# A third gather buffer, 16-piece padding copies, and the last residual additions redistributed in an attention and mixture-of-experts block

### Which function is being tuned?

```python
def attn(x):
    q, k, v = x @ Wq.T, x @ Wk.T, x @ Wv.T
    return softmax(q @ k.transpose(0, 2, 1)) / 16 @ v
def ffn(x):                                     # xf: 4096 tokens x 256
    shared = silu(xf @ Sg) * (xf @ Su) @ Sd
    topk_p, topk_i = top_k(softmax(xf @ Wr), 2)
    routed = sum over e of (silu(xf @ Wg[e]) * (xf @ Wu[e]) @ Wd[e]) * c[:, e]
    return routed + shared                      # c holds topk_p at topk_i, else 0
x = x + attn(layernorm(x))
x = x + ffn(layernorm(x))
```

### What was edited?

There are three `cx` buffers in place of two, and SyncE waits for the gates of three quads back. The third quad's gather is issued ahead of the padding copies. The small per-quad tiles form a ring of six in place of four, and the loops over quads are unrolled by six. Each padding copy is described as 16 rows of 8 tiles' lines instead of 128. On VectorE the expert additions of the last three batches move: that of batch 5 stands between the two hidden products of batch 7, that of batch 6 behind them, and that of batch 7 goes to GpSimd behind its sums. The last down product writes four banks, and its rows are added and stored in four parts instead of two.

```diff
+    RING = 6
-        cx = [also("late rows", f"cx{i}", [P, 4, XW]) for i in range(2)]
+        cx = [also("late rows", f"cx{i}", [P, 4, XW]) for i in range(2)] + [sb("cx2", [P, 4, XW])]
...
-        def quads(eng, step, body=2):
+        def quads(eng, step):
             for q in range(7):
-                step(q, q % 4, first=(q == 0))
-            with eng.Fori(0, (QUADS - 8) // body) as u:
-                for q in range(7, 7 + body):
-                    step(body * u + q, q % 4)
-            step(QUADS - 1, (QUADS - 1) % 4, last=True)
+                step(q, q % RING, (q + 1) // 3, first=(q == 0))
+            with eng.Fori(0, (QUADS - 8) // RING) as u:
+                for q in range(7, 7 + RING):
+                    step(RING * u + q, q % RING, RING // 3 * u + (q + 1) // 3)
+            step(QUADS - 1, (QUADS - 1) % RING, QUADS // 3, last=True)
         def down_banks(b):
-            return bank[2:4] if b == B - 1 else bank[4:6] if b == EARLY - 1 else bank[6:8]
+            return bank[4:6] if b == EARLY - 1 else bank[6:8]
...
-                eng.dma_start(rows_by_expert[bass.ds(end, P), :], rows_by_expert[PAD_ROW:PAD_ROW + P, :])\
+                eng.dma_start(rows_by_expert[bass.ds(end, P), :].rearrange("(a b) x -> a (b x)", a=16),
+                              rows_by_expert[PAD_ROW:PAD_ROW + P, :].rearrange("(a b) x -> a (b x)", a=16))\
                     .then_inc(S["zero_fill"], 16)
...
-                if at_least(q, 2):
-                    sp.wait_ge(S["cgate"], q - 1)
+                if at_least(q, 3):
+                    sp.wait_ge(S["cgate"], q - 2)
...
-            load_quad(0, 0)
-            load_quad(1, 1)
+            for q in range(3):
+                load_quad(q, q)
             sp.wait_ge(S["row_end"], 1)
             sp.wait_ge(S["zero_fill"], 32)
             pad_tails(sp, mybir.EngineType.SP, 0)
-            load_quad(2, 0)
             pad_tails(sp, mybir.EngineType.SP, 4)
-            load_quad(3, 1)
+            load_quad(3, 3)
             pad_tails(sp, mybir.EngineType.SP, 8)
...
-            store_last_half(0)
-            store_last_half(1)
+            for j in range(NT):
+                store_last_rows(j)
...
                 g.tensor_tensor(rows[0], rows[0], rows[1], ALU.add).then_inc(S["y_summed"], 1)
+            hold("y_summed", B)
+            pool.wait_ge(S[f"res_in{B - 1}"], 16)
+            last_rows = res[B - 1].rearrange("p j d -> p (j d)")
+            g.tensor_tensor(last_rows, last_rows, rows[0], ALU.add).then_inc(S["y_last"], 1)
...
-            behind = {4: [0, 1], 5: [2, 3], 6: [4, 5, 6, 7]}
+            behind = {4: [0, 1], 5: [2, 3], 6: [4]}
             for b in range(EARLY, B):
                 d_mul(b, 0)
+                if b == B - 1:
+                    add_experts(B - 3)
                 d_mul(b, 1)
                 d_h(b)
+                if b == B - 1:
+                    add_experts(B - 2)
+                    dve.wait_ge(S["y_added"], B - 1)
                 if b > EARLY:
                     dve.wait_ge(S[f"res_in{b - 1}"], 16)
-                    if b == B - 1:
-                        dve.wait_ge(S["y_added"], B - 1)
                     add_shared(b - 1, res[b - 1])
                 for other in behind.get(b, ()):
                     add_experts(other)
-            last_res = res[B - 1].rearrange("p j d -> p (j d)")
-            dve.wait_ge(S["y_added"], B)
-            for m in range(2):
-                dve.wait_ge(S["ddn"], 2 * (B - 1) + m + 1)
-                cols = slice(m * NT * D // 2, (m + 1) * NT * D // 2)
-                v_.tensor_tensor(last_res[:, cols], down_banks(B - 1)[m][:, :], last_res[:, cols], ALU.add)\
+            dve.wait_ge(S["y_last"], 1)
+            for j in range(NT):
+                dve.wait_ge(S["ddn"], 2 * (B - 1) + j + 1)
+                v_.tensor_tensor(res[B - 1][:, j, :], bank[2 + j][:, 0:D], res[B - 1][:, j, :], ALU.add)\
                     .then_inc(S["last_added"], 1)
...
-                    last = product(down_banks(b)[n // 2][:, n % 2 * D:(n % 2 + 1) * D],
+                    last = product(bank[2 + n][:, 0:D] if b == B - 1 else
+                                   down_banks(b)[n // 2][:, n % 2 * D:(n % 2 + 1) * D],
...
-                    if n % 2:
+                    if n % 2 or b == B - 1:
                         last.then_inc(S["ddn"], 1)
...
-            def c_t(q, par):
-                pe.wait_ge(S[f"cx_in{par}"], 32 * (q - par) + 64)
+            def c_t(q, turn, buffer):
+                pe.wait_ge(S[f"cx_in{buffer}"], 64 * turn + 64)
```

More of the change, by code:

```diff
@@ L251, in block_kernel @@
         front_need = sb("front_need", [P, 1], I32)
[L253 to L256, removed]
+        is_best = [sb(f"is_best{i}", [P, 4]) for i in range(RING)]
+        gate_best = [sb(f"gate_best{i}", [P, 4]) for i in range(RING)]
+        gate = [sb(f"gate{i}", [P, 4]) for i in range(RING)]
+        dest = [sb(f"dest{i}", [P, 4], U32) for i in range(RING)]
         row_end = sb("row_end", [1, E], I32)
@@ L275, in block_kernel @@
             we_h we_l we_hi_out we_hi_in
-            cx_in0 cx_in1 ct cxh cxl cgu cs chm cth chh chl cdn cyr c_out0 c_out1 cbest cdest cgate
+            cx_in0 cx_in1 cx_in2 ct cxh cxl cgu cs chm cth chh chl cdn cyr c_out0 c_out1 cbest cdest cgate
             seen_step front_known xn2_half dx_in3 dx_in4 dx_in5 dx_in6 dx_in7 dgu dsi dhm dhh dhl ddn dsum
             res_in0 res_in1 res_in2 res_in3 res_in4 res_in5 res_in6 res_in7
-            y_in0 y_in1 y_in2 y_in3 y_in4 y_in5 y_in6 y_in7 y_added y_summed last_added out_done""".split()
+            y_in0 y_in1 y_in2 y_in3 y_in4 y_in5 y_in6 y_in7 y_added y_summed y_last last_added out_done""".split()
         S = {n: sem(n) for n in names}
@@ L438, in _, with load_quad @@
             load_weights_hi((B - 1) * NT * D, B * NT * D)
-            def load_quad(q, par):
-                if at_least(q, 2):
-                    sp.wait_ge(S["cgate"], q - 1)
+            def load_quad(q, m):
+                if at_least(q, 3):
+                    sp.wait_ge(S["cgate"], q - 2)
                 rows = of_tiles(mybir.EngineType.SP, 0, q)
                 for s in range(4):
-                    sp.dma_start(cx[par][:, s, :], rows_by_expert[bass.ds(rows[s], P), :]).then_inc(S[f"cx_in{par}"], 16)
+                    sp.dma_start(cx[m % 3][:, s, :], rows_by_expert[bass.ds(rows[s], P), :])\
+                        .then_inc(S[f"cx_in{m % 3}"], 16)
             sp.wait_ge(S["front_known"], 1)
@@ L467, in _ @@
             sp.wait_ge(S["scattered1"], 8 * K * NT * B)
-            load_quad(4, 0)
-            load_quad(5, 1)
+            load_quad(4, 4)
+            load_quad(5, 5)
             sp.wait_ge(S["we_l"], B - 1)
@@ L474, in _ @@
             load_residual(3)
[L475 to L478, removed]
+            with sp.Fori(0, (QUADS - 8) // RING) as u:
+                for q in range(7, 7 + RING):
+                    load_quad(RING * u + q, q % RING)
+            load_quad(QUADS - 1, (QUADS - 1) % RING)
             sp.wait_ge(S["x2T_out"], 16 * (B - 3))
@@ L503, in store_final, with store_last_rows @@
                 sp.dma_start(out_v[ORDER[b]], res[b].rearrange("p j d -> p (j d)")).then_inc(S["out_done"], 16)
-            def store_last_half(m):
-                sp.wait_ge(S["last_added"], m + 1)
-                cols = slice(m * NT * D // 2, (m + 1) * NT * D // 2)
-                sp.dma_start(out_v[ORDER[B - 1]][:, cols], res[B - 1].rearrange("p j d -> p (j d)")[:, cols])\
-                    .then_inc(S["out_done"], 16)
+            def store_last_rows(j):
+                sp.wait_ge(S["last_added"], j + 1)
+                sp.dma_start(out_v[ORDER[B - 1]][:, j * D:(j + 1) * D], res[B - 1][:, j, :]).then_inc(S["out_done"], 16)
             sp.wait_ge(S["c_out0"], 32 * QUADS)
@@ L526, in _ @@
                 store_final(b)
-            store_last_half(0)
-            store_last_half(1)
-            sp.wait_ge(S["out_done"], 16 * (B + 1))
+            for j in range(NT):
+                store_last_rows(j)
+            sp.wait_ge(S["out_done"], 16 * (B - 1 + NT))
         @block.gpsimd
@@ L636, in _, with scatter_outputs @@
             scatter(B - 1, 1)
-            def scatter_outputs(q, m, first=False, last=False):
+            def scatter_outputs(q, m, turn, first=False, last=False):
                 for s in range(3 if last else 4):
@@ L644, in scatter_outputs @@
                                          oob_is_err=False).then_inc(S[f"c_out{m % 2}"], 16)
-            quads(pool, scatter_outputs, 4)
+            quads(pool, scatter_outputs)
             for b in range(B):
@@ L847, in c_y, with c_step @@
                                  scale=gate[m][:, s:s + 1]).then_inc(S["cyr"], 1)
-            def c_step(q, m, first=False, last=False):
+            def c_step(q, m, turn, first=False, last=False):
                 c_silu(q, last)
@@ L853, in c_step @@
                 if not first:
-                    c_y(q - 1, (m - 1) % 4)
```

(17 more changed lines are left out.)

### What does the profiler show before the change?

One profiled execution on the slowest core, in us unless ns is written; L12 is line 12 of the kernel. 1 busy time (PEld: TensorE's weight loads), 2 busy tenths in 40 slices (PEclk: granted clock), 3 DMA queues, 4 the chain that ended last, 5 costly groups with the idle time before them and its releaser, 6 DMA issues.

```text
span 383.5 us, 8758 instructions
## 1 busy us (share of the span) xinstructions
PE 368.9 (96%) x2688; PEld 338.1 (88%) x2689; DVE 267.9 (70%) x770; ACT 223.9 (58%) x466; POOL 221.9 (58%) x252
## 2 busy tenths in 40 slices
PE   7899999999999999998999799899999999999994
PEld 7789888898989889896979799899999999788884
DVE  4778697878889697877677856455556554448994
ACT  3773966749383865918354466576676676423311
POOL 3102515766677576646866657567676766628550
PEclk9999999999999999999999999999999999999998
DMA  8998991532707163964575966755665569869982
GB/s 257 387 287 234 306 358 57 209 153 88 272 15 289 55 233 125 336 242 179 181 238 178 320 209 209 247 181 155 185 194 164 178 197 323 287 262 415 413 338 109
DMA packets 44271, 86.89 MB, mean 227 GB/s; under 512 B 6602, under 2 KB 30799, under 8 KB 42449
## 3 DMA queue, kind: packets, MB, share of 16 engines
q1 hardware_dynamic: 36432, 68.28, 52.2%
q0 software_dynamic: 6864, 16.93, 11.7%
q10 hardware_dynamic: 944, 1.32, 1.0%
HBM read 48.19 MB, written 42.40 MB: 236 GB/s over the span
## 4 chain that ended last, share of the span: by engine, by line
PE 74%; DVE 10%; DMA 7%; ACT 3%; issue 3%; SPq 2%; POOL 0%; DVEq 0%; POOLq 0%; ACTq 0%
PE bank L1281 58%; PE bank L1509 4%; DMA cx<-rows_by_expert 4%; PE bank L1288 3%; PE bank L1398 3%; DVE res_early L1242 2%; DMA y_by_token<-cy,dest 2%; PE bank L1535 1%; SPq L446 1%; ACT cy L846 1%; DVE res_middle L1242 1%; PE bank L1328 1%; DMA x<-in_L_attn_x 1%; PE bank L1330 1%; DVE bank L1088 1%
## 5 line engine op out<-in xcount | busy, mean ns | idle before, releaser
L642 POOL DMA_INDIRECT y_by_token<-cy,dest x79 | 77.8, 985 | 39.5 <-ACT cy L846 20.6
L600 POOL DMA_INDIRECT rows_by_expert<-xn,slot x64 | 63.2, 988 | 22.6 <-issue 20.5
L675 ACT ACTIVATE xn<-x,shift,rstd 128x256 f32 (+1 forms) x58 | 30.2, 591 | 38.3 <-POOL shift L583 38.3
L1281 PE MATMUL bank<-we_hi,cxT_hi 128*128 (+1 forms) x158 | 46.3, 293 | 0.3 <-DVE cxT_lo L881 0.3
L1281 PE MATMUL bank<-we_hi,cxT_lo 128*128 (+1 forms) x158 | 44.5, 282 | 0.0
L1281 PE MATMUL bank<-we_lo,cxT_hi 128*128 (+1 forms) x158 | 44.4, 281 | 0.0
L1281 PE MATMUL bank<-v_hi,pT_hi 128*128 128x256 f32 x128 | 37.0, 289 | 0.0
L1281 PE MATMUL bank<-v_lo,pT_hi 128*128 128x256 f32 x128 | 36.3, 283 | 0.0
L1281 PE MATMUL bank<-v_hi,pT_lo 128*128 128x256 f32 x128 | 36.2, 283 | 0.0
L846 ACT ACTIVATE cy<-bank,gate 128x256 f32<-128x256 f32 x79 | 31.0, 475 | 7.3 <-DMA y_by_token<-cy,dest 4.9
L575 POOL TENSOR_SCALAR var_eps<-mean_var 128x4 f32<-128x4 f32 x14 | 3.2, 228 | 53.0 <-DVE mean_var L903 52.8
(11 more groups left out here) (243 smaller groups left out, 1203.5 us busy)
## 6 DMA issues: line engine op xcount, KB each, us to landing
cx<-rows_by_expert SPq DMA_DIRECT2D x80, 130.0 KB
y<-y_by_token SPq DMA_DIRECT2D x16, 512.0 KB, 10.8
we_hi_dram<-we_hi_part SPq DMA_DIRECT2D x7, 768.0 KB, 4.6
x_dram<-x SPq DMA_DIRECT2D x8, 512.0 KB, 2.8
x<-in_L_attn_x SPq DMA_DIRECT2D x7, 512.0 KB, 7.2
x2T_dram<-x2T_a SPq DMA_DIRECT2D x3, 1024.0 KB
we_hi<-we_hi_dram SPq DMA_DIRECT2D x1, 3072.0 KB, 11.2
rows_by_expert<-pads SPq DMA_DIRECT2D x1, 2080.0 KB
```

The source lines that it names most:

```text
L600: g.indirect_dma_start(rows_by_expert, bass.IndirectOffsetOnAxis(ap=slot[par][:, c:c + 1], axis=0), xn2[par][:, c % NT, :], None).then_inc ...
L642: g.indirect_dma_start(y_by_token, bass.IndirectOffsetOnAxis(ap=dest[m][:, s:s + 1], axis=0), cy[m % 2][:, s, :], None, bounds_check=2 * T ...
L675: last = a.activation(dst[:, j, 0:D], src, ACT.Identity, bias=shift[k][:, j:j + 1], scale=rstd[k][:, j:j + 1])
L1281: last = t_.matmul(dst, l, r, start=(n == 0), stop=(n == 3 * len(terms) - 1))
```

### How fast was the old version?

| what | before |
|---|---|
| time, median of 3 (lowest to highest) | 384.66 us (384.52 to 386.19) |
| the profiled execution's own time | 385.28 us |
| its span | 383.5 us |
| TensorE busy | 368.9 us (96%) |
| VectorE busy | 267.9 us (70%) |
| ScalarE busy | 223.9 us (58%) |
| GpSimd busy | 221.9 us (58%) |
| GpSimd's sum of one batch's expert rows, mean | 2.59 us |

### What was predicted before the run?

TensorE was taken to set the time from the expert stage to the end. Gains of 3.1 + 3.3 + 0.3 = 6.7 us, of which 6 was expected, led to 378.7 us, range 376.6 to 382.2.

### Did it help?

Change in run time: -1.4%.

The changed kernel takes 378.78 us (378.53 to 379.19, 4 runs), against 385.12 us (384.52 to 386.19, 4 runs) for the kernel before: a ratio of 0.986, with an interval of 0.982 to 0.990. The profiled execution's own time is 378.77 us, its span 377.0 us, 6.5 us less than before.

A forecast was written before the change was run, and what follows sets the result against it.

The forecast's parts named there:

- gathers, up to the end of batch 6's down product: Expert stage: earlier gathers remove all three TensorE waits for gathered rows, 3.1 us together, the longest 1.6 us.
- the last wait, the clock, and VectorE's lag behind TensorE: Last down product: most of a 2.1 us wait and 1.7 us of low clock go, VectorE finishing about 1 us behind; 3.3 us.
- from the last addition to the end: Kernel end: last addition falls from 0.69 to about 0.4 us on a quarter of the rows, smaller store; 0.3 us gain.
- That the terms add: Whole change: gains of 3.1, 3.3 and 0.3 us were summed to 6.7 us, of which 6 was expected.
- the rest of the change acts on engines with slack: Beyond TensorE's waits, from the expert stage to the end: the change's other parts fall on engines with slack; no size given.
- The strongest way to the other side: GpSimd's added addition, about 2.6 us, delays batch 5's on VectorE; hidden product late, gather gain lost: 385.5 us; no separate chance.

### Why was the prediction right in its sum and wrong in two of its steps?

The forecast was 378.7 us and the kernel takes 378.78. The cause was named rightly: TensorE no longer waits for gathered rows (3.1 us before) and hardly for the last hidden product (0.2 us in place of 2.1), and with the second wait goes a fall of its clock, so that the last down product takes 3.1 us in place of 4.6. With only the end changed the kernel took 380.60 us and with only the gathers changed 382.53, where the kernel before took 383.61 on the same chip.

That the sum came out so close is in part luck. Two of its terms were off, by 1.3 and 1.5 us in opposite directions, as the spans of the profiled executions show (383.5 us before, 377.0 after), and of a sum of 6.7 us the forecast expected 6 without a reason. The gain also hangs on the kernel before, whose time scatters: it is 6.3 us here and 5.0 us on another chip (383.67 to 378.70 us), while the changed kernel's own time hardly moves.

| step | gain forecast | gain measured |
|---|---|---|
| gathers, up to the end of batch 6's down product | 3.1 us | 4.4 us |
| the last wait, the clock, and VectorE's lag behind TensorE | 3.3 us | 3.3 us (1.92 + 1.54 - 0.15) |
| from the last addition to the end | 0.3 us | -1.24 us |

**The gathers.** This step was right in kind and too small: the forecast took the total of the waits, 3.1 us. At the three places of those waits TensorE's lead over the kernel before grew by 1.72, 1.60 and 0.50 us, 3.8 together, because the transposes behind each wait also ran slower, 1.09 us for eight instead of 0.87. Another 0.6 us came between the experts and batch 6's down product, 0.3 of it a wait for the first shared hidden product that also went; where the rest came from stays open. The wait for gathered rows is also no fixed cost: two other executions with the old gathers had 0.7 and 1.0 us of it in place of 3.1. That fits the spread of the kernel before, 381.2 to 386.2 us over its runs, where the changed one stays within 378.5 to 379.2. It is not all of that spread: with only the gathers changed, and no wait for gathered rows in its trace, the kernel still took 381.5 to 383.1 us, the longer times with the lower granted clock.

**That the terms add.** The forecast summed them as if each stood alone. With only the gathers changed, TensorE was 4.5 us ahead at the end of batch 6's down product and gave 1.9 us of that back: it ran into a longer wait for the last hidden product (3.2 us instead of 2.1) and a lower clock (0.50 for all of the last product, which took 5.5 us instead of 4.6). The sum held because the change takes away that wait too. By the medians on one chip the two parts alone gave 1.1 and 3.0 us, and together, with the last batch stored in halves, 5.0; the 0.9 us between lie within the scatter of the runs, so it is the traces that show the loss.

**The last wait and the clock.** The forecast took off most of the wait of 2.1 us and the 1.7 us that the low clock cost, less a lag of VectorE; this step held in size. With 16 matmuls that nobody reads put into the old wait, and the hidden product no sooner behind batch 6's down product, the granted clock stayed at 1.00 and the last down product took 3.1 us (the forecast had 2.9) instead of 4.6. So the pause and not the place in the program lowered the clock. The Trainium skill says in "TensorE: Matmul & The Clock Gate", "What's actually happening", that a gate in front of the array lets through only a part of the pulses of a 2.4 GHz clock. This case's rows agree: 0.50 is 1.2 GHz, and there one 128x256 matmul started 0.21 us behind the other instead of 0.12.

**Behind the last addition.** This is the step that failed: "on a quarter it is about 0.4, and the store is smaller, so 0.3 us more". The last addition did shrink, from 0.69 to 0.41 us, but the time from its end to the end of the span grew from 2.46 to 3.70 us. Two things end there, close behind each other. The first is the stores. Behind the last addition they had landed after 2.1 us before and after 3.1 us in the changed kernel, which is 1.0 of the 1.24 us. With two stores in place of four it was 2.8 us, and without the 512 KB store of the batch before, which the change had brought close to the end, 2.4 us, so both delay them. Yet neither kernel was faster (378.64 and 378.73 us), for the second thing is GpSimd. The closing drain of that engine, an instruction at the end of its program, ends 7.2 us behind its last addition. Before, that was 6 us ahead of the end. The change put an addition of 3.19 us there, which used up nearly all of the 3.3 us by which GpSimd's sums had come earlier, so that the drain ended at 376.7 us as the rest of the program ended sooner, 0.3 us behind the stores. One more unread addition there, of 3.37 us, made the kernel 3.2 to 3.3 us slower (382.02 us). Without GpSimd's added addition, and with two stores, it took 378.03 us. So the drain holds the end of the changed kernel, but most of the 1.24 us would be lost to the stores without it, and taking away the delay of either alone brings little or nothing. The forecast said that the rest of the change acts on engines with slack; for GpSimd that held while the program ran and not at its end.

**The strongest way to the other side** was that GpSimd's added addition would run against VectorE's addition of batch 5 and the hidden product would be late as before. The two engines did run against each other, without doing harm, though it was GpSimd's last sum that batch 5's addition met. That addition took 2.45 us, and it ended 1.1 us behind the end of the sum, as it had before the change (3.41 us, also 1.1 us behind); the one ahead of it took 1.22 us. GpSimd's added addition met that of batch 6, which took 1.46 us and again ended 1.1 us behind. The Trainium skill says in "SBUF — State Buffer", "Who interferes with whom", that a VectorE instruction with two inputs in SBUF contends with a GpSimd instruction that reads SBUF. The Trainium skill says there too that the port pair which the two share is an exclusive lock, and that the order of issue decides who blocks. These rows agree: the addition, issued behind GpSimd's instruction, ended about its usual length behind that one's end. It was still early enough: TensorE waited 0.2 us.

What was not tried: the 16-piece padding copies by themselves, the ring of six and the longer unrolling by themselves, and the third buffer without the earlier place of the third gather. With the old copies and the new gathers no wait for gathered rows is left, so the copies are not needed for that.

### What carries over to other kernels?

When two waits of the bottleneck engine follow each other, take them away together or look at the later one first: a part of what is won at the earlier is waited away at the later, and the longer pause also costs clock (with only the gathers changed, 1.0 and 0.9 us of 4.5). Before work is moved to an engine with idle time, look at when that engine's last instruction and its closing drain end, against the end of the program, and not only at its busy share. When a faster form of something at the end brings nothing, look whether it did end sooner and another end now hides it. A total of waits is one execution's; when the kernel's own runs scatter by more than a per cent, the wait, or the clock behind it, may be what scatters.

### What did the runs show of the hardware that was not expected?

- GpSimd's closing DRAIN ends 7.2 us behind the end of its last tensor instruction, in the kernel before (369.66 to 376.87 us), with one more addition (372.84 to 380.0) and with one fewer (366.27 to 373.5). VectorE's and ScalarE's end 0.1 us behind theirs (381.04 to 381.1 and 374.84 to 374.9 us in the kernel before).
- In the traced executions, after a pause of TensorE of 2.1 us the granted clock fell about a microsecond into the next product, to 0.66 and 0.57 over two windows; after 3.2 us it stood at 0.50 from the product's start; after 0.8 us it stayed at 1.00. The fall is not the same in every execution of the kernel before: of 25 on one chip, eight have a mean granted clock of 0.998 or more, and the others go down to 0.994.
